# Constant biases of ScalarE's guards and quantization: an immediate in place of a pointer to a tile

### What is the reference?

```python
dA_cumsum = jnp.exp(jnp.cumsum(dA_shift[:, ::-1], axis=1)[:, ::-1])
xs = jnp.cumsum(dB_u * dA_cumsum, axis=1) / (dA_cumsum + 1e-12)     # the guard 1e-12
y = jnp.einsum('bldn,bln->bld', xs, C)
...
def activation_quant(x):
    scale = 127.0 / jnp.maximum(jnp.max(jnp.abs(x), axis=-1, keepdims=True), EPS_Q)
    return jnp.clip(jnp.round(x * scale), -128, 127) / scale
```

### What does the change do?

The two tiles that held the constants, and the memsets that filled them, are gone; five places give the constant itself as the bias. The scales stay pointers where they were.

```diff
-        guard = sb("guard", [128, 1])
-        magic = sb("magic", [128, 2])
...
                     ins = A.activation(
                         gR[:, g % GRING, QT * e:QT * (e + 1)].rearrange("p (b l) -> p b l", b=QB)[:, :, 0:L - 1],
-                        lt[:, :, 1:L], ACT.Tanh, bias=guard[:, :], scale=Ahalf[:, PAIR * j + e, m:m + 1])
+                        lt[:, :, 1:L], ACT.Tanh, bias=HALF_LN_GUARD, scale=Ahalf[:, PAIR * j + e, m:m + 1])
...
-                    ins = A.activation(xq[:, b, :], xq[:, b, :], ACT.Identity, bias=magic[:, 0:1],
+                    ins = A.activation(xq[:, b, :], xq[:, b, :], ACT.Identity, bias=MAGIC,
                                        scale=st[:, q, 6, b:b + 1])
...
-                                 job_bank("q1", q, j)[0:F, 0:256 if j else 512], ACT.Identity, bias=magic[0:F, 1:2]
+                                 job_bank("q1", q, j)[0:F, 0:256 if j else 512], ACT.Identity, bias=-MAGIC
...
-                A.activation(yq[:, b, :], yf[:, b, :], ACT.Identity, bias=magic[:, 0:1], scale=st[:, q, 15, b:b + 1]
+                A.activation(yq[:, b, :], yf[:, b, :], ACT.Identity, bias=MAGIC, scale=st[:, q, 15, b:b + 1]
...
-                             bias=magic[:, 1:2]).then_inc(sem("left_q2"), 1)
+                             bias=-MAGIC).then_inc(sem("left_q2"), 1)
...
-            V.memset(guard[:, :], HALF_LN_GUARD)
-            V.memset(magic[:, 0:1], MAGIC)
-            V.memset(magic[:, 1:2], -MAGIC)
```

### Where does the old version spend its time?

How to read it: one execution, slowest core, us unless ns; L and a number is a source line. 1 busy time by engine, 2 the same in 40 slices (tenths; PEclk the granted TensorE clock), 3 DMA queues, 4 the chain that set the end, 5 groups by cost and what they waited for, 6 DMA issues and landing times.

```text
span 500.5 us, 5088 instructions
## 1 busy us (share of the span) xinstructions
PE 383.7 (77%) x1484; PEld 213.8 (43%) x1484; DVE 404.2 (81%) x484; ACT 337.7 (67%) x601; POOL 367.0 (73%) x288
## 2 busy tenths in 40 slices
PE   4999898776989559987868699886646776665863
PEld 1336576443545235553434356543322442332523
DVE  2441556469989999899899989999999999889665
ACT  1124553587677877767898768896986776897261
POOL 3006650078889889699989999989889999989611
PEclk9999999897999698996895899987987897887975
DMA  8990000092000137100004450000147000000000
GB/s 318 176 163 2 1 2 2 12 386 110 1 1 3 65 130 256 55 1 4 1 1 139 190 175 0 25 4 0 64 165 274 2 17 9 1 1 0 0 25 24
DMA packets 11611, 35.10 MB, mean 70 GB/s; under 512 B 2384, under 2 KB 6272, under 8 KB 11360
## 3 DMA queue, kind: packets, MB, share of 16 engines
q1 hardware_dynamic: 11184, 33.99, 21.4%
q10 hardware_dynamic: 400, 0.79, 0.5%
HBM read 33.40 MB, written 1.38 MB: 69 GB/s over the span
## 4 chain that ended last, share of the span: by engine, by line
PE 31%; DVE 24%; POOL 24%; issue 13%; ACT 6%; DMA 1%; DVEq 0%; POOLq 0%; ACTq 0%
PE PS L606 20%; DVE PS L1328 11%; POOL big L478 11%; POOL big L484 8%; PE PS L836 7%; DVE big L1343 2%; PE PS L756 2%; DVE big L1337 2%; ACT PS L1014 1%; DMA bc<-in_cw_dram 1%; DVE PS L1334 1%; DVE big L1427 1%; POOL big L522 1%; ACT big L1023 1%; DVE big L1289 1%
## 5 line engine op out<-in xcount | busy, mean ns | idle before, releaser
L836 PE MATMUL PS<-big,eighth 128*128 128x384 f32 x384 | 166.2, 570 | 62.3 <-POOL big L484 61.3
L478 POOL TENSOR_TENSOR big<-big,bc 128x768 f32<-128x768 f32 x96 | 174.6, 1831 | 3.1 <-DMA bc<-bc_rows 3.0
L1328 DVE TENSOR_TENSOR_SCAN PS<-PS,big 128x768 f32<-128x768 f32 x96 | 168.5, 1755 | 7.4 <-ACT PS L1014 5.1
L836 PEld LDWEIGHTS PS<-big,eighth 128*128 128x128 f32 x384 | 80.5, 220 | 134.1 <-POOL big L484 81.9
L1014 ACT ACTIVATE PS<-big,Aneg 128x384 f32<-128x384 f32 x192 | 103.8, 573 | 39.4 <-DVE big L1343 25.3
L484 POOL TENSOR_TENSOR big<-big,bc 128x768 f32<-128x768 f32 x60 | 108.7, 1812 | 27.5 <-DVE big L1337 27.2
L1023 ACT ACTIVATE big<-big,guard,Ahalf 128x380 f32<-128x380 f32 x192 | 122.3, 690 | 0.0
L1337 DVE SCALAR_TENSOR_TENSOR big<-big,PS 128x768 f32<-128x768 f32 x60 | 57.0, 950 | 5.4
L443 POOL TENSOR_TENSOR big<-bc,cst_sb 96x1536 f32<-96x1536 f32 x8 | 22.0, 2752 | 42.0 <-ACT bc L924 31.7
L606 PE MATMUL PS<-big 128*64 128x34 f32 (+3 forms) x400 | 39.6, 274 | 1.5 <-ACT big L1157 1.5
L606 PE MATMUL PS<-big,w_in_sb 96*128 96x384 f32 x96 | 36.8, 524 | 1.5 <-DVE big L1289 0.8
(11 more groups left out here) (159 smaller groups left out, 465.6 us busy)
## 6 DMA issues: line engine op xcount, KB each, us to landing
bc<-bc_rows SPq DMA_DIRECT2D x32, 768.0 KB, 4.5
bc<-in_x_cols_dram SPq DMA_DIRECT2D x3, 512.0 KB, 6.5
bc<-in_x_cols_dram SPq DMA_DIRECT2D x1, 1536.0 KB, 8.8
big<-in_f_in_dram SPq DMA_DIRECT2D x1, 768.0 KB, 11.4
out_dram<-h SPq DMA_DIRECT2D x4, 192.0 KB, 2.0
bc<-in_cw_dram ACTq DMA_DIRECT2D x1, 576.0 KB, 5.6
h<-in_bo_dram SPq DMA_DIRECT2D x3, 192.0 KB, 16.8
w_in_sb<-in_w_in_dram SPq DMA_DIRECT2D x1, 576.0 KB, 16.6
```

Source lines behind the costliest of these rows:

```text
L478: P.tensor_tensor(pair(vR[:, g % VRING]), part(du, q, m).unsqueeze(1).broadcast_to([128, PAIR, QT]), rows_of(g, 0), ALU.mult).then_inc(sem ...
L836: ins = pe.matmul(y_sum, eighth[:, :], vR[:, g % VRING, QT * e:QT * (e + 1)], start=False, stop=True, skip_group_check=True)
L1328: V.tensor_tensor_scan(h_, h_, vR[:, g % VRING], 0.0, ALU.mult, ALU.add).then_inc(sem("scan_done"), 1)
```

### How fast was the old version?

| what | value |
|---|---|
| time, median of 3 runs | 503.27 us (502.94 to 504.51) |
| span of the profiled execution | 500.5 us |
| busy: VectorE, GpSimd, ScalarE, TensorE | 404.2, 367.0, 337.7, 383.7 us |
| the same in the stretch of 300 to 400 us | 96.7, 92.6, 82.0, 71.4 us |
| the chain that ended last | PE 31%, DVE 24%, POOL 24%, issue 13%, ACT 6%, DMA 1% |

### Faster or slower?

The edit hardly moved the run time (-0.41%).

The changed kernel takes 500.95 us (median of 20 runs, 497.94 to 503.43) against 503.08 us for the kernel before beside it (20 runs, 501.31 to 504.51). The ratio is 0.9959, with a 95% interval of 0.9945 to 0.9973: about 2 us faster. The times overlap widely, and the execution that was profiled is the longest of the changed kernel, 503.43 us. Its span (501.6 us) is even above that of before (500.5 us). Its main loop starts 1.7 us later: the first scan is at 107.69 us, that of before at 105.97 us. In the eleven traces of this document that start lies between 105.97 and 107.87 us, with pointers and with constants in the guards alike. So the difference of the two spans says nothing about the change; the stretches inside have to be read.

The account below looks back on a forecast made before the run. The main loop was taken as bound by VectorE and GpSimd in turn. Guards 0.8, tail 0.3, quantization 0.3 and decays 1 us make 2.4 us; less 0.7 given back, 503.3 - 1.7 = 501.6 us, range 499.3 to 503.4 us.

Parts of the forecast that it names:

- The price of a pointer: On ScalarE, each pointer operand costs about 80 to 120 ns, taken as 95 ns.
- little of it lies on the path: Of the 22 us that ScalarE's 338 us would lose, only 2.4 us shortens the path before any is given back.
- The guards in the chain: In the chain of waits, eight guards in two pieces of four save 0.8 us together.
- The first piece: Four guards in the chain of waits, at the start of the loop, save 0.4 us.
- The second piece: Four more guards in the chain of waits, between the scans of steps 37 and 39, save 0.4 us.
- the quantization ahead of it: Three quantization instructions that precede the second four guards in the chain of waits save 0.3 us.
- The relief of later decays: Guards queued ahead of six decays that VectorE waited 5.1 us for shrink, saving perhaps another 1 us.
- 0.7 us off the whole: About 0.7 us of the 2.4 us is given back, since VectorE then meets GpSimd or TensorE.
- The tail: Behind the last scan, two input quantization instructions and the eviction after them save 0.3 us.
- The opposite outcome: Earlier evictions put side matmuls before TensorE's state sums for the gates: 505.5 us; slower by over 0.3% had chance 0.09.

Follow-up runs that it names:

- all guards: The kernel before with the constant bias in the 192 guards alone, tiles, memsets and quantization pointers kept: 502.57 us, ratio 0.9980.
- twice the dose: The changed kernel with one constant scale in the guards as well, in place of each channel's and state's own: 500.78 us, ratio 0.9950.
- all but the tail: The kernel before with constant biases in the 192 guards and the 33 quantization instructions of the first three quarters: 502.00 us, ratio 0.9974.

### Why was the prediction right, and where its sum was not?

The main cause of the measured 2 us is not ScalarE's 20 us. The main cause that could be pinned to a place is eight guards, those of steps 0 to 3, at the start of the main loop: with a constant bias in them alone the kernel took 501.27 us, a ratio of 0.9973 (0.9954 to 0.9993), and with a constant in the 184 others alone 503.27 us, a ratio of 1.0012 (0.9991 to 1.0032). They carry about 1.3 of the 2 us. The quantization alone gave about as much (501.77 us, 0.9966), but its parts did not, and its share stays open.

**The price of a pointer was right.** The prediction took 95 ns for a pointer operand, from neighbours of nearly equal width. The guards went from 690 to 598 ns, and without their second pointer too to 506 ns: 92 ns each time. The Trainium skill, page "ScalarE: Activation LUTs", section "What ACT_TABLE_LOAD costs", gives about 93 ns for each pointer operand; the traces agree.

**That little of it lies on the path was right.** Of the 20 us that ScalarE's busy time lost, 14 us turned up as idle time in front of the decays, 53.2 us against 39.4, where it waits for VectorE. Taking away as much again (one scale for all guards, busy time 299.9 us) gave 500.78 us, 0.9950 (0.9927 to 0.9972), hardly more than the change; giving back 18 us with idle activations behind each pair of guards gave 504.07 us, 1.0009 (0.9995 to 1.0024).

**The guards in the chain were half right.** The prediction counted two pieces of four guards that the path runs through, 0.4 us each, and 0.3 us for three quantization instructions ahead of the second piece. The first piece, at the start of the loop, is real: the scan of step 2 comes 0.26 us earlier in every kernel whose first guards have the constant. But by itself it pays nothing. In all eight traces in which GpSimd's next multiplication starts before VectorE's next scan, the scan of step 3 comes 4.32 us after that multiplication, with pointers or with constants. The second piece and the quantization ahead of it, between the scans of steps 37 and 39, saved nothing: from the scan of step 34 to that of step 41 it was 29.26 us before, and 29.38 to 29.42 us in the five traces with constants in these guards.

**The relief of later decays was the step that failed.** The prediction gave another 1 us to guards queued ahead of the six decays that VectorE waited for, and took 0.7 us off the whole because VectorE would then meet GpSimd or TensorE. The waits do shrink, but what they free is given back almost whole. In the changed kernel's trace two of the six, 1.18 and 0.56 us, are gone, and the gaps before the scans of steps 35 and 36 are 1.92 us shorter together. VectorE's next scan with both inputs in SBUF then starts 0.70 us behind a long instruction of GpSimd and takes 2.73 us in place of 0.96, the gap to step 37 grows by 1.77 us, and 0.15 us is left. In the times the 184 guards from step 4 on brought nothing that can be measured (503.27 us, 1.0012).

**In its place stands an order that the prediction did not price.** The 0.26 us meet a neck-and-neck start. With the scan of step 2 done, VectorE runs a scan with both inputs in SBUF just when GpSimd starts a multiplication, 0.17 us behind it in the kernel before. Behind it the scan takes 2.45 us, ahead of it 0.93 us, and the gap between the scans of steps 2 and 3 is 5.2 to 5.9 or 4.3 us; where GpSimd came 1.35 us earlier, in the trace of the change, 4.6 us. From the first scan of the loop to the last it was 356.1 us in the three traces with the scan ahead and 359.0 to 359.7 us in the eight others. GpSimd's start scatters from trace to trace by 0.4 us, more than the 0.26 us, so the constant does not settle the order; it moves the odds. The Trainium skill, page "SBUF — State Buffer", section "SBUF: two separate sides", says that a VectorE instruction with two SBUF inputs and a GpSimd instruction that reads SBUF hold a shared port pair exclusively, and that whoever starts first blocks the other. The traces agree: 0.93 us against 2.45 us for the scan, and 1.81 us against 2.53 us for the multiplication.

That this order is how the eight guards pay in the timed runs is likely, not shown: those runs leave no trace, and the one profiled execution with the eight alone lost the order, by 0.07 us, and was the longest of its twelve. Three things speak for it. First, the scatter: of the nine starts of GpSimd that nothing else disturbed, one lies behind the scan with pointers in the first guards (5.96 us after the scan of step 1), and four or five with the constant there (5.70 us). An estimate from these odds and the 3 us between the two groups of traces is 1.0 to 1.3 us, and the eight guards alone gave 1.3 us. Second, the ten changed kernels whose profiled execution is one of the timed runs: the three with the scan ahead took less than the median of their kernel (500.21 of 503.27 us, 499.66 of 500.78, 500.24 of 502.00), the seven with GpSimd ahead more (one of them by only 0.02 us). The kernel before does not fit in: with GpSimd ahead its span is only 500.5 us, but its main loop starts earliest of all traces (105.97 us, the others 106.32 to 107.87). Third, the spread. Of the runs with a constant in the first guards 38 of 68 lie under 501.6 us, a line drawn afterwards (the change 12 of 20, all guards 5 of 12, twice the dose 9 of 12, all but the tail 5 of 12, the eight 7 of 12), of those with pointers there 10 of 59; but five of these ten belong to the kernel with all quantization constants, and the kernel before itself came under it in 4 of 29 runs on one chip, 2 of 35 on another and 2 of 23 on a third.

**The tail was right in its direct part.** The prediction gave 0.3 us; the quantization and the eviction behind it save 0.19 + 0.09 = 0.28 us. In the traces the tail fell by 1.4 us, from 35.25 to 33.86 us, because VectorE's first product came 4.85 us after the start of the gate and up matmuls in place of 5.33 (mean granted clock around them 0.79 against 0.62), and the last eight matmuls took 0.85 us in place of 1.47 (granted clock 0.99 against 0.50). That is the trace with the six constants alone; in the changed kernel's own trace the tail was 34.88 us. Two other traces with pointers in the tail had it at 34.62 us, with 0.85 us for the last eight matmuls there too, and the times do not confirm more than the direct part: with the six constants of the tail alone 503.00 us, 0.9993 (0.9981 to 1.0005).

**What stays open** is the share of the quantization, and with it where the rest of the 2 us lies. All 39 instructions together took the kernel to 501.77 us, 0.9966 (0.9950 to 0.9983), but the six of the tail alone gave 0.07% and the 33 others alone 0.10% (0.9990, 0.9968 to 1.0012). The intervals allow a sum in between, and no gap between scans names a place. No run took away the two tiles and their memsets alone, so a small part of theirs is not excluded. The opposite outcome that the prediction named, earlier evictions that make TensorE's state sums late (505.5 us), had no run of its own; no kernel with a constant in its guards or its quantization measured clearly slower. So the total of 2 us came out near the forecast of 1.7 us partly by luck: an order that flips took the place of a relief that is given back.

### What carries over to other kernels?

Busy time taken from an engine that waits for another one comes back as idle time; look for the few instructions of it that stand in front of something another engine is about to need, and try the change on those alone. Where runs of one kernel spread by several us, compare traces scan by scan: the order of two engines that start a conflicting pair within some tenths of a microsecond of each other can be worth more than the change itself (3 us here from the first scan to the last). To fix their order may be the better cure; no run here tried it. A single profile per kernel can point the wrong way: here the changed kernel's own trace was longer than that of before, because its main loop began 1.7 us later.

### What did the runs show of the hardware?

- A scan of VectorE of 384 columns with both inputs in SBUF took 0.93 us when it started first and 2.2 to 2.55 us when a multiplication of GpSimd had started up to 0.4 us before it. It then ended about 0.8 us behind the multiplication (115.63 + 1.81 = 117.44 us, the scan's end 118.25 us). GpSimd's multiplication took 2.53 us when the scan had started 0.02 us before it. Behind an instruction of GpSimd of 1152 columns that had started 0.70 us before, the scan took 2.73 us.
- VectorE's main scans, which have an input in PSUM, took 1.73 to 1.77 us in all 96 steps of the kernel before and of the ten others, whatever GpSimd did.
- An activation of one column shows 190 ns in its record, but a pair of them behind the guards of each of the 96 steps raised ScalarE's busy time by 18 us, 0.19 us for each pair.
- In the tail, a start of the matmuls 0.28 us earlier went with a mean granted clock of 0.79 in place of 0.62 over the 8 us around them; whether one makes the other was not settled.
